# Expert logits formed in rows of tokens by six products, in place of two products, a copy and three transpositions

## The chip, the cores and the metric

The kernel runs on one core of one Trainium2 chip. The metric is the device time of one execution in microseconds (us), the median of several. TensorE (PE) multiplies, VectorE (DVE), ScalarE (ACT) and GpSimd (POOL) do the rest, SyncE (SP) starts most transfers. Each engine works through its own list of instructions in order and waits on semaphores that the others count up.

## The reference, cut to what matters

128 images are cut into 196 patches each, projected to tokens of 128 numbers, joined by a class token and 128 text tokens (325 tokens an image), and go through an attention with cumulative sums and a layer with 64 experts. The change is in the first lines of that layer:

```python
h = h + attn(layernorm(h), ...)
xf = layernorm(h).reshape(-1, 128)          # 128 * 325 tokens
logits = xf @ gate_w.T                      # 64 experts
scores = sigmoid(logits)
top_scores, top_idx = top_k(scores, 2)
...                                         # place of each token among its expert's 256 slots
h = h + shared(xf) + routed(xf, top_idx, top_scores)
```

Everything is computed in 32-bit floats.

## The kernel before

Two images (a pair) are worked on at a time, 64 pairs in all. The pairs go through a software pipeline written out by hand: a loop of steps in which each engine runs a fixed list of stages, each for another pair. In TensorE's `body(k)` (line 1026) pair k gets its patch projection (`token`, line 849), pair k-1 its first transposition, values and angles, pair k-2 its attention, pair k-3 and k-4 the rest. After the 64 pairs (the first part) comes the second part: for each two experts, rows of tokens are fetched from memory, multiplied and added to the output.

A pair's 650 tokens lie either in columns (128 partitions of features by 2 x 325 tokens: `x2_t`, the second normalized columns) or in rows (tiles of 128 tokens; tile 1 starts at token 128, tile 2 at token 197, so tiles 1 and 2 overlap). The experts' logits must end in rows, `lg` [128 tokens, 6 tiles, 64 experts], since DVE takes the two greatest along a row (`top_values`, line 1377).

Before, this took four stages for pair z:

- PE `logits` (line 968, the last stage of step z+3) waits for `a_x2t` (ACT's copy `columns_2`, line 694, has written `x2_t`). Two products hold `gate_t` (128 x 64) and stream 325 columns of one image each; image 0 lands in partitions 0 to 63 of PSUM bank 2, image 1 in 64 to 127.
- ACT `logit_columns` (line 707) copies that bank to `lg_t`.
- PE `logit_rows` (line 995, second stage of step z+4, right after `project`, line 1002) waits for the copy and turns `lg_t` over by three transpositions of 128 columns into bank 6.
- ACT `logit_rows` (line 724) copies bank 6 to `lg`; DVE's `top_values` waits for it.

Line numbers of the PE stages that the text below speaks of: `project` 1007, `logit_rows` 999, `gates` 867, `position_out` 919, `shared_1b` 978, `shared_3a` 982, `shared_3b` 962, `shared_1a` 966, `token` 859, `scores` 897, `counts` 906 to 912, `shared_out` 883, `token_rows` 875, `transpose_1` 992, `phase_out` 936, `transpose_2` 955, `values` 1016, `angles` 1023, `logits` 972.

`project` writes PSUM banks 0 and 1; bank 1 was last read by ACT's `columns_2`, and the wait for that was the one in `logits`, which stood ahead of `project` on PE. On ACT the order in a step is `angles` (733), `logit_columns` (710), `distance` (739), `logit_rows` (727), `waves` (745). On DVE `second_rows` (1388) stands ahead of `top_values` (1380, 1382); `slots` (1338) gives the places in memory, `mix` (1360) gives `tot`, for which PE's `project` waits. POOL scatters the rows of a pair to those places by 12 indirect transfers (line 570) once `slots` is done, and forms the reciprocal roots (line 556) in between. SP stores a pair's result after DVE's `add_shared` (1288), and behind these stores it issues the transfers that spread the next images' columns, for which PE's `token` waits.

Of the kernel before, what the change touches and what calls it, by code (L numbers as in the profile page):

```python
# [12 lines left out]
ACT = mybir.ActivationFunctionType  # L13
# [8 lines left out]
L = NIMG + NTXT  # L22
SETS, PLANES = 4, 8
HF = SETS * PLANES
E, TOPK, CAP, FH = 64, 2, 256, 64
PAIRS = B // 2
TILE = 128
# [77 lines left out]
BEHIND = 2  # L105
# [33 lines left out]
def steps(body, begin, end):  # L139

    for k in range(begin, PAIRS + end):
        body(Pair(k))


def wait(eng, sem, pair, back):

    q = pair.back(back)
    if q.runs():
        eng.wait_ge(sem, q.count())
# [57 lines left out]
def program(nc, t, out, slots_d):  # L207
    ctx = ExitStack()
    with ctx:
        def sb(name, shape, dt=F32):  # L210
            return ctx.enter_context(nc.sbuf_tensor(name, shape, dt))
# [14 lines left out]
        ident = cst("ident")  # L226
# [15 lines left out]
        gate_t = sb("gate_t", [D, E])  # L242
# [44 lines left out]
        h2 = sb("h2", [128, 2, 2 * NT, D])  # L287
        xs = sb("xs", [128, 4, 2 * NT, ROW])
        x2_t = sb("x2_t", [D, 2, L])
        lg_t = sb("lg_t", [2 * E, L])  # L290
        lg = sb("lg", [128, 2 * NT, E])
        top = sb("top", [128, 2 * NT, 8])
        topi = sb("topi", [128, 2 * NT, 8], U32)
# [31 lines left out]
        at = [0]  # L325

        def part(*shape):
# [34 lines left out]
        bank = ctx.enter_context(nc.psum_tensor("bank", [128, 8, 512], F32))  # L362
# [7 lines left out]
        s_xin, s_txt, s_store = sems("s_xin"), sems("s_txt"), sems("s_store")  # L370
        s_scat = [sem(f"s_scat{x}") for x in range(4)]
        s_spread = [sems(f"s_spread{n}") for n in range(COPIES)]
        names = """pe_tok pe_th pe_tx pe_k pe_v pe_g pe_sc pe_pf pe_pa0 pe_pa1 pe_ta0 pe_ta1 pe_tx2 pe_f1a  pe_lgt  pe_f3b pe_lg pe_wo pe_o
            v_ht  v_st1 v_mm v_dd v_vs v_ve v_nb v_v v_ma v_mb v_w v_u v_tot v_hb  v_h2 v_st2
             v_max v_lohi v_imax v_idx v_hot v_both v_bp v_cnt v_pick v_place v_over v_slot v_fin
              v_sg  v_sinv 
            a_d0 a_d1 a_d2 a_h a_xh a_xt a_th a_abs a_sin a_qs a_g a_x2 a_x2t a_lgt a_sl a_lg a_small
            p_rs""".split()
        S = {n: sem(n) for n in names}
        enames = """e_tr e_xt e_z e_silu e_g e_y0 e_sel e_wd e_wm e_w e_cur e_ya e_yb e_comb e_sum  # L380
# [158 lines left out]
        @block.gpsimd  # L539
        def _(pool):  # L540
            g = nc.gpsimd
            g.memset(neg_half[:, :], -0.5)
            g.memset(freq[:, :], 0.0).then_inc(s_pre_p, 1)
            pool.wait_ge(s_xin[0], 16 * 2 * C)
            first_columns(g, 2).then_inc(S["a_d2"], 1)
            g.memset(init_rows[:, :, 0:E_COL], 0.0).then_inc(s_pre_p, 1)
            g.memset(init_rows[:, :, E_COL:P_COL], -1.0)
            g.memset(init_rows[:, :, P_COL:T_COL], 0.0)
            pool.wait_ge(s_const, 16)
            g.tensor_copy(init_rows[:, :, T_COL], cst("empty")).then_inc(s_pre_p, 1)  # L550
            pool.wait_ge(s_pre_p, 3)

            def rstd(q):

                pool.wait_ge(S["v_ve"], q.count())
                g.tensor_tensor(out=rs[:, q.u], in0=ve[:, q.u], in1=neg_half[:, :], op=ALU.pow).then_inc(S["p_rs"], 1)  # L556

            def ready(q):

                if first(q):  # L560
                    pool.wait_ge(s_init, 16 * (SLOTS // 1024 + 1))

                pool.wait_ge(S["v_slot"], q.count())

            def scatter(q, part):

                i = part % NT
                nt = TILES[i][1]
                for r in range(TOPK):
                    g.indirect_dma_start(  # L570
                        out=slots_d, out_offset=bass.IndirectOffsetOnAxis(
                            ap=slot[0:nt, q.x, r, part:part + 1], axis=0),
                        in_=xs[0:nt, q.x, part, :], in_offset=None, bounds_check=SLOTS - 1,
                        oob_is_err=False).then_inc(s_scat[q.x], 16)

            def body(k):
                p4 = k.back(4)
                p8 = k.back(8)
                if p8.runs():
                    ready(p8)  # L580
                    scatter(p8, 0)
                    scatter(p8, 1)
                    scatter(p8, 2)
                if p4.runs(BEHIND):
                    rstd(p4)
                if p8.runs():
                    scatter(p8, 3)
                    scatter(p8, 4)
                    scatter(p8, 5)
            steps(body, 4, 8)  # L590

            for u in range(2):
                pool.wait_ge(s_store[u], 16 * NT * (PAIRS // 2))

            last_row = pool.to_reg(TOKENS + SPARE - 1)

            def add(q):

                for e, ready in enumerate(("e_ya", "e_yb")):
                    wait_expert(pool, X[ready], q)  # L600
                    wait_expert(pool, e_add[e], q, 1, 32)
                    for m in (2 * e, 2 * e + 1):
                        g.indirect_dma_start(  # L603
                            out=out, out_offset=bass.IndirectOffsetOnAxis(ap=etok[:, q.load, m:m + 1], axis=0),
                            in_=ysum[:, q.load, m, :], in_offset=None, bounds_check=last_row,
                            compute_op=ALU.add).then_inc(e_add[e], 16)

            expert_pairs(pool, add)
            for e in range(2):
                pool.wait_ge(e_add[e], (E // 2) * 32)  # L610
# [3 lines left out]
        def _(act):  # L614
            a = nc.scalar
# [88 lines left out]
                                       bias=nb[:, k.u, i:i + 1], scale=rs[:, k.u, i:i + 1])  # L704
                ins.then_inc(S["a_xh"], 1)

            def logit_columns(z):

                act.wait_ge(S["pe_lgt"], z.count())
                a.activation(lg_t[:, :], bank[:, 2, 0:L], ACT.Copy).then_inc(S["a_lgt"], 1)  # L710

            def shared_silu(z):

                act.wait_ge(S["pe_f1a"], z.count())
# [55 lines left out]
            def body(k):  # L770
                n1 = k.back(-1)
                p1 = k.back(1)
                p2 = k.back(2)
                p3 = k.back(3)
                p4 = k.back(4)
                if n1.runs():
                    if not early(n1, 2):
                        turn_columns_2(n1)
                if p4.runs():
                    score_parts(p4)  # L780
                if p2.runs():
                    weighted_halves(p2)
                if p4.runs():
                    shared_silu(p4)
                if n1.runs():
                    if not early(n1, 1):
                        turn_columns_1(n1)
                if p1.runs():
                    normal_1(p1)
                if p3.runs():  # L790
                    normal_2(p3)
                if p1.runs():
                    columns_1(p1)
                if k.runs():
                    image_rows(k)
                if p3.runs():
                    columns_2(p3)
                if n1.runs():
                    if not early(n1, 0):
                        turn_columns_0(n1)  # L800
                if p1.runs():
                    angles(p1)
                if p3.runs():
                    logit_columns(p3)
                if p1.runs():
                    distance(p1)
                if p3.runs():
                    logit_rows(p3)
                if p1.runs():
                    waves(p1)  # L810
                    gate(p1)
# [14 lines left out]
        def _(pe):  # L826
            mm = nc.tensor.matmul
            tr = nc.tensor.transpose
# [3 lines left out]
            for m in range(SHIFT):  # L832
                ins = tr(bank[0:KROWS, (4, 6)[m // 4], (m % 4) * D:(m % 4 + 1) * D], w_pad[:, m, :], ident)
# [131 lines left out]

                mm(bank[:, 0, 0:L], sw1[:, :], x2_t[:, 0, :], start=True, stop=True).then_inc(S["pe_f1a"], 1)

            def logits(z):

                pe.wait_ge(S["a_x2t"], z.count())  # L970
                for s in range(2):
                    ins = mm(bank[E * s:E * s + E, 2, 0:L], gate_t[:, :], x2_t[:, s, :], start=True, stop=True)
                ins.then_inc(S["pe_lgt"], 1)

            def shared_1b(z):

                wait(pe, S["v_h2"], z, -1)
# [16 lines left out]

            def logit_rows(z):

                pe.wait_ge(S["a_lgt"], z.count())
                for i, (t0, _) in enumerate(TILES):
                    ins = tr(bank[:, 6, i * TILE:(i + 1) * TILE], lg_t[:, t0:t0 + TILE], ident)
                ins.then_inc(S["pe_lg"], 1)  # L1000

            def project(y):

                pe.wait_ge(S["v_tot"], y.count())
                for s in range(2):
                    for i, (t0, _) in enumerate(TILES):
                        ins = mm(bank[:, s, i * D:(i + 1) * D], tot[:, s, t0:t0 + TILE], wo[:, :], start=True, stop=True)  # L1007
                ins.then_inc(S["pe_wo"], 1)
# [17 lines left out]
            def body(k):  # L1026
                p1 = k.back(1)
                p2 = k.back(2)
                p3 = k.back(3)
                p4 = k.back(4)  # L1030
# [33 lines left out]
                if p1.runs():  # L1064
                    values(p1)
                    angles(p1)
                if p3.runs():
                    logits(p3)
            steps(body, 0, 4)

            def turn(q):
# [557 lines left out]
```

## Time and profile before

| what | value |
|---|---|
| time, median of 3 runs | 1671.61 us (1670.58 to 1673.52) |
| profiled execution, its own time | 1674.54 us |
| its span, first to last instruction | 1672.7 us |
| PE busy | 1479.1 us, 88% |
| DVE busy | 1425.4 us, 85% |
| ACT busy | 1246.2 us, 75% |
| POOL busy | 1232.1 us, 74% |

The profile is of one execution. PE stands for products, PEld for TensorE's loads of the operand that stays in the array; the two overlap. A product of 32-bit floats appears as two product records and two load records, a transposition as one of each. A product's length in the records holds the time until its last result is out, so consecutive products overlap in them; how often they can start is read from their starts or from the chain of waits. First part: about 0 to 1395 us; second part: from about 1415 us on.

### The profile page before, as it was taken

How to read it: one execution, taken by the hardware profiler on the slowest of the kernel's cores; microseconds unless marked ns; L12 is line 12 of the kernel's file. 1: busy time of each engine (PE TensorE's matmuls, PEld its weight loads, DVE VectorE, ACT ScalarE, POOL GpSimd, SP SyncE). 2: the span in 40 equal slices, each digit the busy share in tenths (PEclk: the TensorE clock that was granted, in tenths of full speed). 3: DMA queues.
4: the chain of work that ended last, by engine and by line, in shares of the span. 5: the costliest groups of instructions: out<-in, count | busy, mean ns of one | idle time of the engine just before them, and what ended most of it. 6: DMA issues, size and time to landing. Idle time of an engine off the chain costs nothing.

```text
span 1672.7 us, 30735 instructions
## 1 busy us (share of the span) xinstructions
PE 1479.1 (88%) x9222; PEld 1137.5 (68%) x9222; DVE 1425.4 (85%) x5700; ACT 1246.2 (75%) x2190; POOL 1232.1 (74%) x973
## 2 busy tenths in 40 slices
PE   2689999999999999999999999999999972776762
PEld 1467777777777777777777777777777751554551
DVE  3369999999999999999999999999999983786671
ACT  2699999999999999999999999999999740111110
POOL 0117778787878787878787878787777786688887
PEclk8799999999999999999999999999999985999885
DMA  9867677777777677766666666666665102576653
GB/s 160 236 149 150 148 145 145 139 137 128 124 125 123 119 117 117 113 113 113 117 118 118 118 118 118 116 115 116 113 115 100 43 17 62 95 117 92 104 81 34
DMA packets 259612, 193.58 MB, mean 116 GB/s; under 512 B 65049, under 2 KB 238932, under 8 KB 259448
## 3 DMA queue, kind: packets, MB, share of 16 engines
q1 hardware_dynamic: 206040, 172.87, 54.5%
q0 software_dynamic: 51200, 17.87, 9.3%
q10 hardware_dynamic: 2208, 0.89, 0.4%
q8 instruction: 74, 1.21, 0.4%
q14 instruction: 90, 0.74, 0.2%
HBM read 84.28 MB, written 83.73 MB: 100 GB/s over the span
## 4 chain that ended last, share of the span: by engine, by line
PE 66%; POOL 14%; issue 8%; DMA 6%; ACT 3%; SPq 2%; DVE 2%; POOLq 0%; DVEq 0%
PE bank L859 12%; POOL out_rows L603 9%; PE bank L936 7%; PE bank L919 7%; POOL slot_rows L570 5%; PE bank L1007 5%; PE bank L883 4%; PE bank L1016 4%; PE bank L897 4%; PE bank L867 3%; DMA img<-img 2%; PE bank L1023 2%; DMA out_rows<-img,etok 2%; PE bank L992 2%; PE bank L982 2%
## 5 line engine op out<-in xcount | busy, mean ns | idle before, releaser
L570 POOL DMA_INDIRECT slot_rows<-xs,slot x768 | 877.9, 1143 | 276.3 <-issue 251.8
L620 ACT ACTIVATE img<-img 84x980 f32<-84x980 f32 x190 | 340.0, 1790 | 21.8 <-DMA img<-in_x 12.2
L859 PE MATMUL bank<-img,w_tok 126*128 126x392 f32 (+1 forms) x640 | 228.8, 505 | 32.8 <-DMA img<-img 27.2
L603 POOL DMA_INDIRECT out_rows<-img,etok x128 | 198.9, 1554 | 55.2 <-issue 34.5
L556 POOL TENSOR_TENSOR rs<-ve,neg_half 128x12 f32<-128x12 f32 x66 | 152.3, 2307 | 94.4 <-DVE ve L1236 89.7
L859 PEld LDWEIGHTS bank<-img,w_tok 126*128 126x128 f32 (+1 forms) x640 | 124.0, 195 | 120.0 <-DMA img<-img 25.3
L919 PEld LDWEIGHTS bank<-pos_a,v 128*128 128x128 f32 x768 | 139.9, 190 | 42.5
L690 ACT ACTIVATE xs<-h,nb,rs 128x128 f32<-128x128 f32 x384 | 154.1, 482 | 5.0 <-DVE nb L1241 5.0
L919 PE MATMUL bank<-pos_a,v 128*128 128x325 f32 (+2 forms) x768 | 155.7, 338 | 0.0
L703 ACT ACTIVATE xh<-h,nb,rs 128x128 f32<-128x128 f32 x384 | 154.0, 481 | 0.7 <-DVE nb L1241 0.7
L936 PE MATMUL bank<-a_t,v 128*128 128x325 f32 (+2 forms) x768 | 150.5, 346 | 0.3 <-DVE a_t L1295 0.3
L820 ACT ACTIVATE img<-bank 128x256 f32<-128x256 f32 x32 | 12.3, 384 | 176.4 <-PE bank L1085 171.8
L936 PEld LDWEIGHTS bank<-a_t,v 128*128 128x128 f32 x768 | 126.6, 192 | 22.1 <-DVE a_t L1295 0.5
L1113 PE MATMUL bank<-img,mate 128*128 128x128 f32 x504 | 77.3, 317 | 65.2 <-issue 65.2
L1113 PEld LDWEIGHTS bank<-img,mate 128*128 128x128 f32 x504 | 71.2, 226 | 72.0 <-issue 72.0
L1007 PEld LDWEIGHTS bank<-wo,tot 128*128 128x128 f32 x768 | 90.6, 191 | 32.6 <-issue 30.5
L697 ACT ACTIVATE x_t<-bank 128x650 f32<-128x650 f32 x64 | 45.6, 713 | 81.7 <-PE bank L955 81.7
L883 PE MATMUL bank<-sw,su 128*128 128x128 f32 x768 | 103.3, 285 | 0.0
L1007 PE MATMUL bank<-wo,tot 128*128 128x128 f32 x768 | 102.8, 284 | 0.6 <-DVE tot L1360 0.6
L897 PEld LDWEIGHTS bank<-kq 64*128 64x128 f32 x768 | 65.7, 186 | 50.2 <-issue 33.6
L1016 PE MATMUL bank<-wv,x_t 128*128 128x128 f32 x768 | 96.3, 275 | 0.8 <-ACT x_t L722 0.8
L883 PEld LDWEIGHTS bank<-sw,su 128*128 128x128 f32 x768 | 92.6, 195 | 0.0
(196 smaller groups left out, 3586.0 us busy)
## 6 DMA issues: line engine op xcount, KB each, us to landing
img<-in_x SPq DMA_DIRECT2D x384, 150.1 KB
img<-img SPq DMA_DIRECT2D x254, 160.8 KB
img<-img SPq DMA_DIRECT2D x128, 128.6 KB
out_rows<-fin SPq DMA_DIRECT2D x128, 128.0 KB
slot_rows<-xs,slot POOLq DMA_INDIRECT x768
slot_rows<-init_rows SPq DMA_DIRECT2D x16, 540.0 KB, 9.2
img<-slot_rows SPq DMA_DIRECT2D x32, 270.0 KB, 3.3
h<-in_txt SPq DMA_DIRECT2D x64, 128.0 KB, 5.2
```

Source lines behind the costliest of these rows:

```text
L556: g.tensor_tensor(out=rs[:, q.u], in0=ve[:, q.u], in1=neg_half[:, :], op=ALU.pow).then_inc(S["p_rs"], 1)
L570: g.indirect_dma_start(out=slots_d, out_offset=bass.IndirectOffsetOnAxis(ap=slot[0:nt, q.x, r, part:part + 1], axis=0), in_=xs[0:nt, q.x, ...
L603: g.indirect_dma_start(out=out, out_offset=bass.IndirectOffsetOnAxis(ap=etok[:, q.load, m:m + 1], axis=0), in_=ysum[:, q.load, m, :], in_o ...
L620: a.activation(cols[:, b0:b0 + nb, :], raw[:, q.u, :].rearrange("p (t b) -> p b t", b=P)[:, b0:b0 + nb, :], ACT.Copy)\
L690: ins = a.activation(xs[:, z.x, i, 0:D], h2[:, z.u, i, :], ACT.Identity, bias=nb[:, m.u, 2 * NT + i:2 * NT + i + 1], scale=rs[:, m.u, 2 * ...
L703: ins = a.activation(xh[:, i, :], h[:, k.u, i // NT, i % NT, :], ACT.Identity, bias=nb[:, k.u, i:i + 1], scale=rs[:, k.u, i:i + 1])
L859: ins = mm(bank[:, 5, 0:2 * PATCHES], w_tok[r, m, :], xk[r, k.u, :, m, :], start=(m == 0), stop=(m == SHIFT - 1))
L883: ins = mm(bank[:, 4 + s, i * D:(i + 1) * D], su[:, s, t0:t0 + TILE], sw2[:, :], start=True, stop=True)
L919: ins = mm(bank[:, 6 + s, i * TILE:L], v[:, y.u, s, i, :], pos_a[:, BEGIN[i]:BEGIN[i + 1]], start=(i == 0), stop=(i == NT - 1))
L936: ins = mm(bank[:, 6 + s, i * TILE:L], v[:, y.u, s, i, :], flat[:, BEGIN[i]:BEGIN[i + 1]], start=(i == 0), stop=(i == NT - 1))
L1007: ins = mm(bank[:, s, i * D:(i + 1) * D], tot[:, s, t0:t0 + TILE], wo[:, :], start=True, stop=True)
L1016: ins = mm(bank[:, 4 + s, i * D:(i + 1) * D], x_t[:, s, t0:t0 + TILE], wv[:, :], start=True, stop=True)
```

## The change

The logits of a tile of tokens are formed in rows at once: for each of three tiles and two images one product that holds a 128 x 128 piece of `x2_t` and streams the 64 columns of `gate_t`, into the place of bank 6 where the transpositions wrote. `logits`, `logit_columns`, `lg_t` and two semaphores are gone. PE's `logit_rows` waits for `a_x2t`, and so does `project` for the pair behind it. POOL's loop is renumbered (its index starts at 2 where it started at 4, and it speaks of pairs k-2 and k-6 for k-4 and k-8).

```diff
@@ vector of tiles
-        lg_t = sb("lg_t", [2 * E, L])
@@ GpSimd
             def body(k):
-                p4 = k.back(4)
-                p8 = k.back(8)
-                if p8.runs():
-                    ready(p8)
-                    scatter(p8, 0)
...
-                if p4.runs(BEHIND):
-                    rstd(p4)
...
-            steps(body, 4, 8)
+                p2 = k.back(2)
+                p6 = k.back(6)
+                if p6.runs():
+                    ready(p6)
+                    scatter(p6, 0)
...
+                if p2.runs(BEHIND):
+                    rstd(p2)
...
+            steps(body, 2, 6)
@@ ScalarE
-            def logit_columns(z):
-
-                act.wait_ge(S["pe_lgt"], z.count())
-                a.activation(lg_t[:, :], bank[:, 2, 0:L], ACT.Copy).then_inc(S["a_lgt"], 1)
@@ ScalarE, body
                     angles(p1)
-                if p3.runs():
-                    logit_columns(p3)
-                if p1.runs():
                     distance(p1)
@@ TensorE
-            def logits(z):
-
-                pe.wait_ge(S["a_x2t"], z.count())
-                for s in range(2):
-                    ins = mm(bank[E * s:E * s + E, 2, 0:L], gate_t[:, :], x2_t[:, s, :], start=True, stop=True)
-                ins.then_inc(S["pe_lgt"], 1)
@@
             def logit_rows(z):
 
-                pe.wait_ge(S["a_lgt"], z.count())
+                pe.wait_ge(S["a_x2t"], z.count())
                 for i, (t0, _) in enumerate(TILES):
-                    ins = tr(bank[:, 6, i * TILE:(i + 1) * TILE], lg_t[:, t0:t0 + TILE], ident)
+                    for s in range(2):
+                        at = (2 * i + s) * E
+                        ins = mm(bank[:, 6, at:at + E], x2_t[:, s, t0:t0 + TILE], gate_t[:, :], start=True, stop=True)
                 ins.then_inc(S["pe_lg"], 1)
 
             def project(y):
 
                 pe.wait_ge(S["v_tot"], y.count())
+                wait(pe, S["a_x2t"], y, 1)
@@ TensorE, body
                     values(p1)
                     angles(p1)
-                if p3.runs():
-                    logits(p3)
```

## Rows read from the trace of the kernel before

**Rows 1.** Busy time per stretch: PE, PEld, DVE, ACT, POOL; granted clock; DMA share; GB/s.

```profile
800.00:1000.00 200.00, 200.00 (x1241) 154.79 (x1241) 192.70 (x735) 184.97 (x326) 159.29 (x129) 1.00 0.69 115
...
1300.00:1400.00 100.00, 77.46 (x463) 59.58 (x461) 82.14 (x329) 51.18 (x109) 78.85 (x69) 0.87 0.16 37
```

**Rows 2.** Chain of waits through one step: start us, us, engine and line, records.

```profile
1000.19 0.55 PE bank L972 x4
1000.74 1.53 PE bank L1007 x12
1002.28 0.33 PE bank L999 x3
1002.60 1.10 PE bank L867 x4
...
1018.43 1.34 PE bank L1016 x12
1019.77 0.70 PE bank L1023 x4
1020.47 0.55 PE bank L972 x4
```

**Rows 3.** Single loads of the held operand in order: start us, length us, line, shapes.

```profile
1004.42 0.19 PEld L919 LDWEIGHTS bank<-pos_a,v 128*128 128x128 f32 x1
...
1004.53 0.19 PEld L978 LDWEIGHTS bank<-x_t,sw 128*128 128x128 f32 x1
...
1004.64 0.19 PEld L978 LDWEIGHTS bank<-x_t,sw 128*128 128x128 f32 x1
```

**Rows 4.** The products at the same place, PE's order of time.

```profile
1004.42 0.33 PE L919 MATMUL bank<-pos_a,v 128*128 128x69 f32 x2
...
1004.48 0.27 PE L919 MATMUL bank<-pos_a,v 128*128 128x69 f32 x1
1004.59 0.49 PE L978 MATMUL bank<-x_t,sw 128*128 128x325 f32 x1
```

**Rows 5.** Loads by line, 800 to 1200 us: busy us, mean ns.

```profile
L1016 PEld LDWEIGHTS bank<-wv,x_t 128*128 128x128 f32 x228 | 27.0, 192 | 0.0
...
L972 PEld LDWEIGHTS bank<-x_t,gate_t 128*64 128x64 f32 x76 | 5.5, 137 | 4.9
```

**Rows 6.** PE's order of time in step 3, where no logits stand before `project`.

```profile
82.04 1.60 PE L1007 MATMUL bank<-wo,tot 128*128 128x128 f32 x12
```

**Rows 7.** ACT's order of time in one step.

```profile
1001.03 0.44 ACT L710 ACTIVATE lg_t<-bank 128x325 f32<-128x325 f32 x1
...
1002.64 0.49 ACT L727 ACTIVATE lg<-bank 128x384 f32<-128x384 f32 x1 [0.26 <-PE bank L999]
...
1018.47 0.71 ACT L697 ACTIVATE x_t<-bank 128x650 f32<-128x650 f32 x1 [1.13 <-PE bank L955]
```

**Rows 8.** DVE's order of time in the same step.

```profile
1002.31 0.96 DVE L1388 TENSOR_TENSOR h<-bank,hbo 128x768 f32<-128x768 f32 x1 [0.17 <-PE bank L1007]
1003.19 0.17 DVE L1380 TENSOR_SCALAR xs<-xs 128x6 f32<-128x6 f32 x1
...
1017.71 0.16 DVE L1338 TENSOR_TENSOR slot<-slotf,over 128x12 int32<-128x12 f32 x1
...
1018.77 0.84 DVE L1360 TENSOR_TENSOR tot<-gsets,gpos 128x650 f32<-128x650 f32 x1
```

**Rows 9.** PE's `token` where it waited for a transfer.

```profile
1191.04 3.56 PE L859 MATMUL bank<-img,w_tok 126*128 126x392 f32 x10 [0.45 <-DMA img<-img]
...
1253.51 3.56 PE L859 MATMUL bank<-img,w_tok 126*128 126x392 f32 x10 [0.77 <-DMA img<-img]
```

**Rows 10.** POOL's scatters, in a full step and at the end of the first part.

```profile
1018.65 0.97 POOL L570 DMA_INDIRECT slot_rows<-xs,slot  x1 [0.66 <-issue]
...
1363.52 0.97 POOL L570 DMA_INDIRECT slot_rows<-xs,slot  x1 [0.30 <-issue]
...
1399.20 0.97 POOL L570 DMA_INDIRECT slot_rows<-xs,slot  x1 [0.30 <-issue]
```

**Rows 11.** DVE's `slots` of the pairs 61 and 63, the last.

```profile
1361.66 0.17 DVE L1338 TENSOR_TENSOR slot<-slotf,over 128x12 int32<-128x12 f32 x1
...
1395.12 0.21 DVE L1338 TENSOR_TENSOR slot<-slotf,over 128x12 int32<-128x12 f32 x1
```

More of the change, by code:

```diff
@@ L372, in program @@
         s_spread = [sems(f"s_spread{n}") for n in range(COPIES)]
-        names = """pe_tok pe_th pe_tx pe_k pe_v pe_g pe_sc pe_pf pe_pa0 pe_pa1 pe_ta0 pe_ta1 pe_tx2 pe_f1a  pe_lgt  pe_f3b pe_lg pe_wo pe_o
+        names = """pe_tok pe_th pe_tx pe_k pe_v pe_g pe_sc pe_pf pe_pa0 pe_pa1 pe_ta0 pe_ta1 pe_tx2 pe_f1a    pe_f3b pe_lg pe_wo pe_o
             v_ht  v_st1 v_mm v_dd v_vs v_ve v_nb v_v v_ma v_mb v_w v_u v_tot v_hb  v_h2 v_st2
@@ L376, in program @@
               v_sg  v_sinv
-            a_d0 a_d1 a_d2 a_h a_xh a_xt a_th a_abs a_sin a_qs a_g a_x2 a_x2t a_lgt a_sl a_lg a_small
+            a_d0 a_d1 a_d2 a_h a_xh a_xt a_th a_abs a_sin a_qs a_g a_x2 a_x2t  a_sl a_lg a_small
             p_rs""".split()
@@ L576, in body @@
             def body(k):
-                p4 = k.back(4)
-                p8 = k.back(8)
-                if p8.runs():
-                    ready(p8)
-                    scatter(p8, 0)
-                    scatter(p8, 1)
-                    scatter(p8, 2)
-                if p4.runs(BEHIND):
-                    rstd(p4)
[L586 to L589, printed above, removed]
-            steps(body, 4, 8)
+                p2 = k.back(2)
[3 more added lines that the diff above has]
+                    scatter(p6, 0)
+                    scatter(p6, 1)
+                    scatter(p6, 2)
+                if p2.runs(BEHIND):
+                    rstd(p2)
+                if p6.runs():
+                    scatter(p6, 3)
+                    scatter(p6, 4)
+                    scatter(p6, 5)
+            steps(body, 2, 6)
             for u in range(2):
```

## The prediction

> **What bounds the kernel now.** I read the busy times by stretch first. From 800 to 1000 us PE is busy 200.00 of 200 us at the full granted clock (1.00, that is 2.4 GHz), while DVE has 192.70, ACT 184.97 and POOL 159.29 [rows 1]. A busy PE need not be a full PE, since the records overlap, so I went on to the chain of waits. Between 120 and 1170 us it consists of PE alone, stage after stage with no gap: one step runs from one `logits` to the next, 1000.19 to 1020.47 us, 20.28 us [rows 2], and `token` starts again after 20.27 or 20.28 us in all but a few of the 50 steps there. So for most of the first part the order written for PE is the time: what a stage takes of PE's array is paid in full, and what it takes of the other engines is not paid at all unless one of them has less slack than I find below. After 1300 us this ends (PE 77.46 of 100 us [rows 1]): the last steps have no `token`, and POOL's scatters become the last to finish.
>
> **What is removed from PE.** `logits`: two products, four records, 0.55 us of the chain in each step. `logit_rows`: three transpositions, 0.33 us [rows 2]. Together 0.88 us per step. The 0.55 us are cheap for what they do: 2 x 2 records of 325 columns, while `gates`, which streams as many columns with a 128-wide operand, takes 1.10 us [rows 2]. The two images' products hold 64 columns each, in different halves of the array, and stream at the same time.
>
> The Trainium skill has this as a piece of advice (TensorEngine Tiling (Array Packing), Performance Considerations): with 64 or fewer streamed columns, swap the held and the streamed operand and tile the array by columns. The kernel before is in that form and the change leaves it; the trace's 0.55 against 1.10 us agrees with the factor of two that the page gives.
>
> **What is added to PE.** Six products, twelve records, each holding a new 128 x 128 piece and streaming 64 columns. No row shows 64 columns of 32-bit floats behind a full load, so I bound a record by its neighbours.
>
> - By streaming: 325 columns take 0.275 us a record (1.10 / 4 [rows 2]), 0.85 ns a column, so 64 columns take 0.054 us. The shortest full-width stream in the trace, 69 columns, had the next product start 0.06 us later, 1004.42 to 1004.48 [rows 4]. If nothing else counted, twelve records would take about 12 x 0.057 = 0.68 us.
> - By loading: the full loads around that place start at 1004.42, 1004.53 and 1004.64, that is 0.11 us apart [rows 3], and the product behind the second short stream starts only 0.11 us after it, 1004.48 to 1004.59 [rows 4], though its 69 columns had taken 0.06 us before: there the load is late, not the stream. The mean lengths of loads say the same: 192 ns for 128 held columns, 137 ns for 64 [rows 5], so 64 more held columns cost 55 ns and 128 cost 0.11 us. Twelve loads take 12 x 0.11 = 1.32 us, and each stream lies under the next load.
> - `values` has the very same twelve loads, pieces of normalized columns, and streams 128 columns behind each; it takes 1.34 us [rows 2]. The dearest stage of that form is `project`, 1.53 us [rows 2].
> - If load and stream could not overlap at all: 12 x (0.11 + 0.057) = 2.0 us.
>
> I take 1.34 us, the row with the same loads; halving its stream gains nothing, because the load was as long as the stream. Rows alone leave 0.68 to 2.0 us; 1.32 to 1.53 are the ends for "bound by loads".
>
> The skill's page TensorE: Matmul & The Clock Gate (LDWEIGHTS) gives a load as its columns divided by 1.2 per ns, 107 ns for 128. With it the twelve would be 1.28 us and a step 0.06 us shorter than by my row. Another rule of that page is weighed as a rival below.
>
> **Sum per step.** +1.34 - 0.55 - 0.33 = **+0.46 us**, a step of 20.74 us.
>
> **Side terms on PE.** `project` is slower than `values` (1.53 against 1.34 us [rows 2]) because it follows products that use half of the array's columns. I asked whether that surcharge goes with `logits`: no, `angles` (64-wide too) now stands directly before it, and at 82.04 us, where no `logits` ran, `project` took 1.60 us from first start to last end [rows 6], as it does behind `logits`. Zero. The wait added to `project` is for `x2_t`, which ACT's copy finishes at 1018.47 + 0.71 = 1019.18 us [rows 7]; `project` starts now at 1000.74 + 20.28 = 1021.02 us and would start at 1020.47: 1.3 us of slack. Were the copy late, the whole PE list would stand behind it, but it would have stood behind the same wait in `logits` before. Zero; a tenth at most.
>
> **Ride-alongs.** ACT loses the copy of 0.44 us [rows 7]. It is not the bound, so this buys nothing; instead ACT's `logit_rows` waits longer. Relative to the end of `angles`, the six products end 0.46 us later than the transpositions did, so `lg` comes 0.46 us later, ACT idles at that place some 0.26 + 0.44 + 0.46 = 1.2 us instead of 0.26 [rows 7], and everything behind it on ACT moves by 0.46 us, exactly as PE's own list does. Before PE's next wait on ACT nothing is lost. DVE reaches `top_values` at 1003.19 [rows 8], with `lg` there at 1003.13; it will now wait about 0.4 us there and be late by that against a PE list that is late by 0.46. `mix` ended at 1019.61, 1.4 us ahead of `project`'s start at 1021.02 [rows 2, 8]; 0.86 remain after `logits` is gone. POOL is started each step by `slots`: 1017.87 plus latency to 1018.65 with the odd gap of 0.66 where 0.30 is usual [rows 8, 10]. It needs 20.28 less 0.36 = 19.9 us a step, so 20.74 suits it. POOL's renumbered loop gives the same instructions in the same order with the same waits: pair c's roots between the scatters of pair c-4 before and after. Zero from both sides. The freed tile and semaphores cost and save no instruction. SP's queue has nothing moved.
>
> **How many steps pay.** PE's list is the chain from step 4 on. In the last stretch pair 61's slots are ready at 1361.83 but POOL begins its scatters only at 1363.52, with the ordinary gap of 0.30; pair 63's are ready at 1395.33 and begun at 1399.20 [rows 10, 11]. So from pair 60's slots (step 64) POOL runs by itself to the end, and up to 3.9 us of lateness in the last three steps are hidden. That makes steps 4 to 64, 61 steps: 61 x 0.46 = 28.1 us. In three steps late in the run `token` waited for a transfer (1191.04 the first, 1253.51 the last of the three [rows 9]) and the steps were 20.89, 20.88 and 21.21 us; a PE list of 20.74 fits below these, so they don't grow: -3 x 0.46 = -1.4 us. Total **+26.7 us**. The second part is untouched and starts that much later.
>
> The profiled execution took 1674.54 us, 0.2% more than the median of 1671.61, so the sum can be put on either: 1701.2 on the profile, 1698.3 on the median. Predicted: **1698 us**, slower.
>
> **Rivals.**
>
> 1. *Loads hide behind streams* (the other side). If twelve short records cost only their streams, 0.68 us, a step shrinks by 0.20 us, 61 x 0.20 = 12 us, 1659 us. It decides once a record costs less than 0.88 / 12 = 0.073 us. For it: the first 69-column record took 0.06 us. Against: the second took 0.11, and the loads stand 0.11 us apart. A page rule goes further this way: TensorE: Matmul & The Clock Gate (Back-to-back issue gap) gives streamed columns divided by 2.4 per ns plus 2.5 ns, 29 ns for 64, and lets the next loads be pulled ahead; by it twelve records are 0.35 us and the kernel 1639 us. The same rule misses this trace by two for 325 columns (138 against 275 ns a record). Chance 0.08.
> 2. *Load and stream in turn.* 2.0 us, +1.12 a step, 61 steps, +68 us: 1740 us. Against: `values` has both at 0.11 us each in 0.11 us a record. Chance 0.06.
> 3. *The ring through ACT and DVE becomes the bound.* `project` 1.53, six products 1.34, to `top_values` 0.59 (1002.60 to 1003.19), DVE to the end of `mix` 16.42 (1003.19 to 1019.61), back to `project`: 19.9 us, 0.85 under the step [rows 2, 8]. If contention made it 21.0, +0.3 a step, +18 us: 1716 us. Chance 0.06.
> 4. *A partial overlap about cancels out*, 0.8 to 1.1 us for the twelve: 1667 to 1685 us. Nothing in the rows favours it. Chance 0.05.
>
> **Numbers.** Forecast 0.75, with its own range 1694 to 1711 (1.32 to 1.53 us for the twelve: +0.44 to +0.65 a step, some 25.4 to 38 us). The range for 8 in 10 adds a little below for rival 4: 1689 to 1711. A change under 0.2% (3.3 us) counts as none. Faster: rival 1 and a sliver of 4, 0.09. Same: 0.03. Slower: 0.88.
>
> **What would show it.** The new profile's step from `token` to `token` should be 20.74 us; six products at `logit_rows` 1.3 to 1.4 us in the chain of waits; their loads 0.11 us apart; ACT's idle time before its `logit_rows` about 1.2 us a step; PE still without a gap. The forecast is wrong if the loads there stand closer than 0.08 us, or if PE shows idle time in full steps (then another ring bounds).

## The result, and the profile after

The changed kernel takes 1699.12 us (median of 8, 1698.23 to 1701.54) against 1672.08 us before in the same comparison: ratio 1.0163, 95% interval 1.0152 to 1.0174. That is 27.0 us slower; 26.7 were forecast. The profiled execution after took 1705.43 us with a span of 1703.6 us; that of before 1674.54 and 1672.7. The forecast for the profiled execution was 1701.2 us, so that one came 4.2 us above it.

The changed code shortens the file, so lines differ: `project` is now 994, `logit_rows` 985, `gates` 858, `values` 1003, `angles` 1010, `token` 850. First the chain of waits through one full step of the kernel after (start us, us, engine and line, records), to lay beside [rows 2]:

```profile
1000.01 1.34 PE bank L1003 x12
1001.35 0.70 PE bank L1010 x4
1002.05 1.54 PE bank L994 x12
1003.58 1.29 PE bank L985 x12
1004.87 1.15 PE bank L858 x4
...
1020.75 1.34 PE bank L1003 x12
```

From `values` to `values` it is 20.74 us, where it was 20.28. The six products take 1.29 us and `gates` behind them 1.15 where it had 1.10, so the stage is worth 1.34; 0.55 and 0.33 us are gone. No other stage of the step has changed its length by more than 0.01 us.

The single loads of `logit_rows`, in the kernel after (start us, length us), beside [rows 3]:

```profile
1003.76 0.19 PEld L985 LDWEIGHTS bank<-gate_t,x_t 128*128 128x128 f32 x1
...
1003.87 0.19 PEld L985 LDWEIGHTS bank<-gate_t,x_t 128*128 128x128 f32 x1
...
1003.98 0.19 PEld L985 LDWEIGHTS bank<-gate_t,x_t 128*128 128x128 f32 x1
...
1004.54 0.19 PEld L985 LDWEIGHTS bank<-gate_t,x_t 128*128 128x128 f32 x1
...
1004.65 0.19 PEld L858 LDWEIGHTS bank<-x_t,wg 128*128 128x128 f32 x1
...
1004.76 0.19 PEld L858 LDWEIGHTS bank<-x_t,wg 128*128 128x128 f32 x1
```

They stand 0.11 us apart all along, and the first two loads of `gates` too: behind the last short stream `gates` still waits for a load, which is the 0.05 us by which it has grown (its first product is 0.49 us long in the records, the next 0.44).

What ACT and DVE do around it, in their order of time in the kernel after, beside [rows 7, 8]:

```profile
1004.91 0.49 ACT L721 ACTIVATE lg<-bank 128x384 f32<-128x384 f32 x1 [0.87 <-PE bank L985]
...
1003.91 0.94 DVE L1373 TENSOR_TENSOR h<-bank,hbo 128x768 f32<-128x768 f32 x1
1005.43 0.46 DVE L1365 TENSOR_SCALAR xs<-xs 128x6 f32<-128x6 f32 x1 [0.58 <-ACT lg L721]
...
1021.09 0.84 DVE L1345 TENSOR_TENSOR tot<-gsets,gpos 128x650 f32<-128x650 f32 x1
```

ACT's idle time before the copy of the logits has grown from 0.26 to 0.87 us, and DVE, which did not wait before its greatest values, waits 0.58. That is more than the 0.4 forecast, since DVE's wait of 0.17 us ahead of `second_rows` [rows 8] is gone (L1373). `tot` is done at 1021.93, and `project` starts at 1022.79: 0.86 us are left, as forecast. Busy time by stretch in the kernel after (PE, PEld, DVE, ACT, POOL; granted clock; DMA share; GB/s), beside [rows 1]:

```profile
800.00:1000.00 200.00, 200.00 (x1261) 157.99 (x1260) 188.87 (x720) 178.82 (x311) 155.18 (x125) 1.00 0.67 111
```

PE is as full as before, at the same granted clock of 1.00, and each other engine has more room.

### The profile page after: what moved, and what is told of

It reads as the page before. It is cut to its first block, busy times and chain, and to the rows that moved or that the text cites. A ratio compares the mean times of both kernels' runs of the same rounds, so it can differ in the third digit from the quotient of the medians.

```text
span 1703.6 us, 31374 instructions
## 1 busy us (share of the span) xinstructions
PE 1504.3 (88%) x9542; PEld 1183.1 (69%) x9542; DVE 1427.9 (84%) x5700; ACT 1231.0 (72%) x2126; POOL 1227.5 (72%) x973
## 4 chain that ended last, share of the span: by engine, by line
PE 75%; POOL 7%; DMA 5%; issue 5%; DVE 4%; ACT 2%; SPq 1%; POOLq 0%; DVEq 0%
PE bank L850 12%; PE bank L927 8%; PE bank L910 7%; POOL out_rows L602 7%; PE bank L994 6%; PE bank L874 5%; PE bank L1003 5%; PE bank L985 5%; PE bank L888 4%; PE bank L858 4%; PE bank L1010 2%; PE bank L976 2%; PE bank L946 2%; PE bank L966 2%; PE bank L962 2%
## 5 line engine op out<-in xcount | busy, mean ns | idle before, releaser
L994 PEld LDWEIGHTS bank<-wo,tot 128*128 128x128 f32 x768 | 91.8, 193 | 34.0 <-issue 30.5
L985 PE MATMUL bank<-gate_t,x_t 128*128 128x64 f32 x768 | 93.3, 272 | 0.8 <-ACT x_t L696 0.8
```

Of the source, the lines that this page charges most:

```text
L985: ins = mm(bank[:, 6, at:at + E], x2_t[:, s, t0:t0 + TILE], gate_t[:, :], start=True, stop=True)
```

## The experiments

The mechanism to test: in full steps PE's list is the time, and a record of a product costs the longer of its load (0.11 us for 128 columns held) and its stream (0.85 ns for each column of 32-bit floats). The rivals: the added wait does it; a record costs load plus stream; a record has a fixed price; the time comes from ACT's or DVE's side.

**Everything but the products.** The kernel before, with the wait in `project` and POOL's renumbered loop.

```diff
             def project(y):
                 pe.wait_ge(S["v_tot"], y.count())
+                wait(pe, S["a_x2t"], y, 1)
@@ GpSimd: pairs k-2 and k-6 for k-4 and k-8, loop from 2 for 4
```

> The kernel before with everything of the change but the products: POOL's renumbered loop and the wait for the normalized columns in project. My theory (both are free): 1672 us, within 0.2% of before, step 20.28 us. Rival (the new wait holds PE's list up, and the loads are innocent): most of the 27 us, about 1699 us.

Measured: 1672.01 us, ratio to before 0.9998 (0.9989 to 1.0008); `token` starts again after 20.28 us. So the wait and the renumbered loop cost nothing. This kernel still has ACT's copy, which the changed one has not; apart from that, whose share a run below measures, the loss lies in the products.

**Twice the stream.**

```diff
-  ins = mm(bank[:, 6, at:at + E], x2_t[:, s, t0:t0 + TILE], gate_t[:, :], ...)
+  ins = mm(bank[:, 6, at:at + 2 * E], x2_t[:, s, t0:t0 + TILE],
+           gate_t[:, :].rearrange("p (o e) -> p o e", o=1).to_broadcast([128, 2, E]), ...)
```

> The changed kernel with 128 columns streamed in each of the six products in place of 64 (gate_t twice; the second half is written over by the next product). My theory (a record costs its load, 0.11 us, and the stream hides under it): the twelve records take 1.34 in place of 1.29 us, 1699 to 1702 us. Rival (a record costs load plus stream, or its stream plus a fixed time): 12 x 0.054 = 0.65 us more per step, 1738 us.

Each product writes its 64 columns twice, and the next one writes over the second copy. Measured: 1701.23 us, ratio 1.0172 (1.0155 to 1.0189), 2 us above the changed kernel; the runs of the two overlap, and the step is 20.74 us in both. The chain of waits of this kernel, one step:

```profile
1018.56 1.34 PE bank L1005 x12
...
1020.60 1.53 PE bank L996 x12
1022.13 1.34 PE bank L985 x12
1023.47 1.10 PE bank L858 x4
```

1.34 + 1.10 is the same 2.44 us as 1.29 + 1.15. Twice the columns streamed add nothing to the step: the stream lies under the load. The rival of load plus stream (1738 us) is out.

**Three times the stream.** As above with 3 for 2.

> The same with 192 columns streamed. My theory: the stream of 192 columns, 0.162 us at 0.846 ns a column, is now longer than the load, so the twelve take 1.95 us, 0.66 more than with 64, and the kernel about 1738 us. Rival (load plus stream): 12 x 0.108 = 1.3 us more per step, 1777 us. Rival (time per record fixed by issue): no change from 1699 us.

Measured: 1737.83 us, ratio 1.0401 (1.0384 to 1.0419). The same view of this kernel:

```profile
1002.86 1.53 PE bank L996 x12
1004.39 1.95 PE bank L985 x12
1006.35 1.09 PE bank L858 x4
```

1.95 us for twelve is 0.163 us a record, 0.846 ns for each of the 192 columns. Past the point where the stream outgrows the load (about 130 columns) it is paid in full. So the price of such a record is neither fixed nor a sum: it is the longer of the two. And the chain holds over the whole run: +0.61 us in the step, 38.7 us in the time, 63 times as much where 61 steps were counted.

**Fewer columns held.**

```diff
-  for i, (t0, _) in enumerate(TILES):
+  for i, (t0, nt) in enumerate(TILES):
...
-  ins = mm(bank[:, 6, at:at + E], x2_t[:, s, t0:t0 + TILE], gate_t[:, :], ...)
+  ins = mm(bank[0:nt, 6, at:at + E], x2_t[:, s, t0:t0 + nt], gate_t[:, :], ...)
```

> The changed kernel with 69 columns held in place of 128 for the middle tile of tokens (its other 59 tokens are not used), 4 of the 12 records. The rows of the logits tile behind them are stale and never used. My theory: 4 x 59 / 128 x 0.107 = 0.20 us less per step, 12 us in all, 1687 us. Rival (a record's cost does not depend on the columns held): 1699 us.

The middle tile has 69 tokens of its own, the other 59 are also in the third tile; this kernel leaves their rows of the middle tile as they were. Measured: 1687.55 us, ratio 1.0091 (1.0075 to 1.0108), 11.6 us under the changed kernel. The chain, and the loads by shape in this kernel (busy us, mean ns):

```profile
1012.78 1.54 PE bank L994 x12
1014.32 1.09 PE bank L985 x12
1015.41 1.15 PE bank L858 x4
```

```profile
L985 PEld LDWEIGHTS bank<-gate_t,x_t 128*128 128x128 f32 x158 | 20.9, 192 | 0.0
...
L985 PEld LDWEIGHTS bank<-gate_t,x_t 128*69 128x69 f32 x80 | 6.6, 143 | 0.0
```

A load of 69 columns is 49 ns shorter than one of 128; four of them are the 0.20 us by which the stage has shrunk. The streams are unchanged, so only the loads can have done it.

**ACT's copy put back.** In the changed kernel a copy of 128 x 325 stands between `distance` and `logit_rows` on ACT.

```diff
+            def idle_copy(k):
+
+                a.activation(lg_t[:, :], ph_t[:, :], ACT.Copy)
...
                     angles(p1)
                     distance(p1)
+                    idle_copy(p1)
```

> The changed kernel with a copy of 128 x 325 put back on ACT, at its old place ahead of ACT's logit_rows (it reads the angles and nothing reads what it writes). My theory (ACT's 0.44 us lie in its wait for the six products): 1699 us, step 20.74 us. Rival (ACT's time counts, so the change gained up to 0.44 us a step there and lost it again): up to 0.44 x 61 = 27 us more, 1726 us.

The expectation speaks of the old place; the copy stood one stage, `distance`, behind it, and it reads `ph_t` and no bank, so it waits for nothing of PE's. Measured: 1699.06 us against 1699.12 without the copy. ACT's order of time in this kernel:

```profile
1018.67 0.46 ACT L709 ACTIVATE lg_t<-ph_t 128x325 f32<-128x325 f32 x1
1019.64 0.49 ACT L726 ACTIVATE lg<-bank 128x384 f32<-128x384 f32 x1 [0.50 <-PE bank L991]
```

The copy fits into the wait for PE, which falls from 0.87 to 0.50 us. What the change takes off ACT is worth nothing in the step, which is 20.74 us with the copy and without.

**The removed products, twice.** The kernel before with `logits` repeated.

```diff
+                for _ in range(2):
-                for s in range(2):
-                    ins = mm(bank[E * s:E * s + E, 2, 0:L], gate_t[:, :], x2_t[:, s, :], ...)
+                    for s in range(2):
+                        ins = mm(bank[E * s:E * s + E, 2, 0:L], gate_t[:, :], x2_t[:, s, :], ...)
```

> The kernel before with its two column-tiled products done twice. Theory (a stage on PE costs its full time in the chain, and this one 0.55 us): 61 x 0.55 = 34 us more, 1706 us. Rival (the two halves of the array overlap only with what stands around them, and the pair alone costs as much as a 128-wide one, 1.10 us): 67 us more, 1739 us.

Measured: 1702.27 us, ratio 1.0183 (1.0167 to 1.0198), 30.5 us more than before; 34 were expected. The chain of this kernel:

```profile
1020.75 0.70 PE bank L1024 x4
1021.45 1.09 PE bank L973 x8
1022.54 1.53 PE bank L1008 x12
1024.08 0.33 PE bank L1000 x3
```

Eight records take 1.09 us in place of 0.55 for four: the half-width pair costs 0.55 us by itself, and the removed term is sized rightly. The step is 20.82 us, +0.54, and 30.5 us are 56 such steps, not 61; the late steps of the kernel before account for most of that. From the sixth `token` to the last the profiled execution takes 28.7 us more than that of before: 58 x 0.546 is 31.7, less 3.0 us by which steps before were longer than 20.28; none is late here.

**A version that keeps the halves of the array.** The rule of price shows what the change gave up: `logits` used both halves at once. Rows of tokens can be had that way too, if each tile is held as two pieces of 64 columns, one in each half. Placed behind `angles`, the products need no extra change of width; the wait for `tot` moves ahead with them, since DVE must have read bank 6.

```diff
             def logit_rows(z):
+                wait(pe, S["v_tot"], z, -1)
                 pe.wait_ge(S["a_x2t"], z.count())
...
-                        ins = mm(bank[:, 6, at:at + E], x2_t[:, s, t0:t0 + TILE], gate_t[:, :], ...)
+                        for c in range(2):
+                            n = 64
+                            ins = mm(bank[64 * c:64 * c + n, 6, at:at + E],
+                                     x2_t[:, s, t0 + 64 * c:t0 + 64 * c + n], gate_t[:, :], ...)
@@ project
-                wait(pe, S["a_x2t"], y, 1)
@@ body: no longer behind project
                     values(p1)
                     angles(p1)
+                if p3.runs():
+                    logit_rows(p3)
```

> Logits in rows without copy and transpositions, but each tile held as two pieces of 64 columns in the two halves of the array, twelve products that stream 64 columns, placed behind angles, which uses the array the same way. If loads of the two halves run side by side: 12 pairs of records at 0.057 us, 0.68 us, against 0.88 before: step 20.08 us, 1660 us, faster than both kernels. Rival (one load at a time, 24 x 0.055): 1.32 us, as in the changed kernel, 1699 us. Rival (48 short instructions are bound by issue): between them or above.

Measured: 1663.3 us, ratio 0.9949 (0.9935 to 0.9962): 8.4 us faster than before, 36 faster than the changed kernel. Its chain, and its loads in PEld's order of time:

```profile
1013.39 1.34 PE bank L1006 x12
1014.74 0.70 PE bank L1013 x4
1015.43 0.70 PE bank L988 x24
1016.13 1.53 PE bank L997 x12
```

```profile
1015.85 0.14 PEld L988 LDWEIGHTS bank<-gate_t,x_t 128*64 128x64 f32 x2
```

Twenty-four records in 0.70 us are 0.029 us each, and the second view has two loads within 0.14 us, the length of one [rows 5]: they start 0.006 us apart, and such a pair of halves comes every 0.058 us, about what one load or stream of 64 columns takes (0.055 us). The halves load side by side. If issue sets a bound, it lies no higher than this pace. The step is 20.10 us where 20.08 was expected, and 61 x 0.18 would be 11 us, but the medians differ by 8.4. Some steps are longer, up to 20.91 us, and `token` waits for its transfers in four between 150 and 1290 us, for 1.7 us in all. Behind the sixth `token` the steps of this kernel's profiled execution hold 3.5 us above 58 x 20.10; in that of e1_frame, whose steps are those of the kernel before, the same sum is 0.5 us, in that of before 3.0. Lateness of this size covers the missing 2.6 us, but it differs from one execution to the next. That a shorter PE list meets the transfers more often, the reverse of what the forecast used for the changed kernel, would fit; one profile of each kernel does not show it.

**The same at the change's place.** The half-width products between `project` and `gates`, both full-width.

> The same twelve half-width products, left where the change has them, between project and gates, both full-width. Theory (each change between full and half width costs some 0.15 to 0.2 us, as angles takes 0.70 for 0.55 us of streams and project 1.53 for 1.34): two more changes, 0.35 us a step, 21 us more than with the products behind angles, 1681 us if those give 1660. Rival (the width costs nothing): the same time as behind angles.

Measured: 1680.49 us, ratio 1.0056 (1.0041 to 1.0072), 17 us above the version behind `angles`, where 21 were expected. Its chain:

```profile
1006.67 0.70 PE bank L1013 x4
1007.37 1.53 PE bank L997 x12
1008.90 0.85 PE bank L987 x24
1009.75 1.29 PE bank L858 x4
```

The 24 records take 0.85 in place of 0.70, and `gates` 1.29 in place of 1.10: 0.15 us into the half-width form and 0.19 out of it, 0.34 together, and the step is 20.44 against 20.10 us. The rival that the width costs nothing is out. From the sixth `token` to the last it is 17.2 us more than behind `angles`, as in the medians: 58 x 0.34 is 19.9, less the 2.7 us by which the late steps there are more (3.5 against 0.8 us). The Trainium skill says this of the array (TensorEngine Tiling (Array Packing), Tiling Modes): changing the mode drains it, changing only the tile does not. The measured price of a change here is 0.15 to 0.19 us.

## Why the prediction was right, point by point

- *What bounds.* Right. Every edit to PE's list moved the step by what it moved the stage, within 0.02 us: +0.46, +1.07 (three times the stream), +0.27 (fewer held), +0.54, -0.18 us, against 20.28 us. The edits to ACT, POOL and the wait moved nothing.
- *The removed 0.55 and 0.33 us.* Right. The first was repeated and cost 0.54 again. The 0.33 had no run of its own; the step of 20.74 us is 20.28 - 0.55 - 0.33 + 1.34, so it fits.
- *The added 1.34 us.* Right: 1.29 in its own rows and 0.05 in `gates`. That a load of 128 columns decides was read from two records with 69 columns and from loads 0.11 us apart [rows 3, 4]; doubling the stream and shortening the loads have now shown it. The figure that the Trainium skill's page TensorE: Matmul & The Clock Gate (LDWEIGHTS) gives, 107 ns, makes 1.28 us of the twelve, also within 5% of the measured stage. The formula of the Trainium skill which the first rival took up (same page, Back-to-back issue gap) stands there for a product by itself, not for a stream of loads and products. For the 32-bit products here it does not hold either way: by it 192 columns would be 82 ns, measured are 163, and at 192 columns it is the stream that counts, not the load.
- *The change of width stays.* Right: `project` still takes 1.54 us behind `angles`.
- *ACT's idle time.* The mechanism was right, the size was not: 1.2 us were forecast, 0.87 came. The sum took the copy at its length of 0.44. ACT's order of time before, `angles` and `distance` with the copy [rows 7] between them, and then the same two after:

```profile
1000.62 0.52 ACT L733 ACTIVATE ph_t<-bank,bkq 128x325 f32<-128x325 f32 x1
...
1001.35 1.03 ACT L739 ACTIVATE ph_a<-ph_t,const 128x325 f32<-128x325 f32 x2
```

```profile
1002.47 0.51 ACT L727 ACTIVATE ph_t<-bank,bkq 128x325 f32<-128x325 f32 x1
1003.02 1.02 ACT L733 ACTIVATE ph_a<-ph_t,const 128x325 f32<-128x325 f32 x2
```

  From start to start it was 0.73 us and is 0.55: consecutive records overlap, the copy held the queue for 0.32 us (1001.03 to 1001.35), and part of that had covered `distance`'s own wait for `angles`. Removing it freed 0.18 us, and 0.26 + 0.18 + 0.46 = 0.90.
- *The steps that pay, and the late ones.* Right in the sum, not in its parts. From the sixth `token` to the last, 58 steps, it was 1179.06 us before (135.40 to 1314.46) and is 1204.57 after (137.58 to 1342.15): +25.5, where 58 x 0.46 is 26.7 and the late steps were to take back 1.4. That the net of the late steps is 1.5 is luck: the forecast let three stay as long as they were. Instead the 3.0 us by which steps before were longer than 20.28 are gone, and 1.5 us above 20.74 came in other places; the largest is a step of 21.78 us at 512 us:

```profile
512.32 3.56 PE L850 MATMUL bank<-img,w_tok 126*128 126x392 f32 x10 [0.86 <-DMA img<-img]
```

  Ahead of the sixth `token` there are 2.2 us more where two steps of 0.46 were due, and behind the last one, up to the second part's first fetch, 1.1 us more (103.06 against 101.98) where 0.5 was due. In the second part the two profiled executions differ by 2.1 us (258.4 against 256.3), though no instruction of it has changed. The four add up to the 30.9 us between the spans. Two of them are spread: over the ten kernels profiled here the second part takes 254.8 to 258.4 us, and the sixth `token` starts at 132.8 us in the run with ACT's copy, whose PE list is that of the changed kernel, against 137.58. So what the profile shows surely is the 25.5 us of the full steps. That the medians differ by 27.0 us where 26.7 were forecast is closer than the parts of the sum were known, and to that extent luck; the step of 20.74 us is not.
- *The end of the first part.* Not as forecast. It said that POOL runs by itself from pair 60's slots on (step 64) and hides lateness up to 3.9 us. Pair 63's slots were ready at 1423.82 and its first scatter began at 1427.97, so it is still begun 4.2 us late. But the chain of waits before is in POOL much earlier than step 64:

```profile
1264.32 0.33 POOL slot_rows L570
```

  The chain after stays with PE to the last `token` (but for the late step at 512 us), goes on through the six products, ACT's copy of the logits and DVE, and enters POOL only at the last slots:

```profile
1356.22 1.30 PE bank L985 x12
...
1357.54 0.50 ACT lg L721
...
1358.07 0.30 DVE xs L1365
...
1423.64 0.18 DVE slot L1323
...
1423.85 0.03 POOLq L569
...
1423.91 0.49 POOL slot_rows L569
...
1427.97 0.08 POOL slot_rows L569
```

  So the steps behind the last `token` pay for the later logits. The wait for the last slots ends, by these rows, while scatters of pair 62 are still to run, so the cover seems thinner than the gap between slots and scatter from which I read it. That reading is not tested; the missed cover cost at most 0.6 us, the 1.1 named above less the 0.5 due.

## What to carry to other kernels

On a full TensorE list, where each product holds a new operand, price each record of a product as the longer of two: the load of what it holds, by its columns, and its stream. With 32-bit floats both ran at about 0.85 ns a column here, at the granted clock of 1.00, so a product that streams fewer columns than it holds is paid by what it holds; swap the operands, or hold it in halves of the array that load side by side. And keep stages of one width together: each change between half and full width was 0.15 to 0.19 us here.

Work taken off engines with slack (the copy, 0.44 us a step) bought nothing, and a saving on the bounding engine can come out smaller than the sum when transfers stand close behind it (8.4 us for 11 in the version with halves).

## What the runs showed of the hardware that was not expected

- Twenty-four loads and as many products, each 64 held and 64 streamed columns in alternating halves, passed in 0.70 us, 0.029 us for each pair of records. I had counted issue as a possible bound there.
- The same short products between full-width ones cost 0.34 us more a step, half of their own time.
- A copy of 0.44 us on ACT, taken out from between two instructions of which the second needs the first's result, freed 0.18 us.
